# Linear attention in a fused transformer kernel: f16 high/low pairs of the local part replaced by f32 tiles, one exponential for the feature map

### What is the reference?

```python
def elu1(x): return jax.nn.elu(x) + 1.0
q, k, v = proj(w_q), proj(w_k), proj(w_v)          # 16 heads of 16, S = 512
sq, sk = elu1(q), elu1(k)
out_m = einsum('bhsd,mhde->mbhse', sq, memories)   # 4 memories
rel   = einsum('bhsd,mhd->mbhs', sq, memory_norms)
out_m = out_m / clip(rel, EPS, None)[..., None]
weights = softmax(rel.mean(axis=-1), axis=0)
mem_out = einsum('mbhse,mbh->bhse', out_m, weights)
kv_cum = cumsum(einsum('bhsd,bhse->bhsde', sk, v), axis=2)
k_cum  = cumsum(sk, axis=2)
num = einsum('bhsd,bhsde->bhse', sq, kv_cum)
den = clip(einsum('bhsd,bhsd->bhs', sq, k_cum), EPS, None)
out = g * mem_out + (1.0 - g) * num / den[..., None]
# whole layer: x += attn_a(norm x) @ w_o.T; x += ffn(norm x) (ternary weights);
#              x += attn_b(norm x) (rotary, causal softmax); x += ffn(norm x)
```

### What does the change do?

1. The local part of the loop: the high/low split of the masked products (`ah`, `al`) and of the values (`vp`) goes. The masked products stay f32 (`am`) and are multiplied with f32 values (`va`) in `local_sums`, eight matmuls that leave the sums transposed (32 rows for each head) in the bank of the products; ScalarE copies them to `lts`; two matmuls against columns of the identity turn them back and add them to the output's bank.
2. Keys are transposed in f32 straight from `sq`, in two jobs instead of three; the states are built from f32 keys and values, without the three products of parts.
3. The feature map: the projection's accumulation starts with a product of two constant rows (`lift` x `shift_row`) that adds the constant 1 (times the scale), and elu(x)+1 = max(x+1, min(exp(x), 1)) takes one exponential with a bias of -1 and one VectorE instruction.
4. On the DMA queue each transfer group gets a turn of its own, and the strings of turns of all engines are new.
5. `t6`, `skt` and `lts` lie in other parts of the shared buffers.

```diff
 SK_CHUNKS = [(0, 1), (2,)]
-            jobs += [(("PR", n + 1, k), "am", n + 2) for k in range(2)]
+            jobs += [(("PR", n + 1, k), ("am", "lts")[k], n + 2) for k in range(2)]
...
-                        G.tensor_tensor(Q.alp[:, n % 2, :, :], am[:, n % 2, :, :], Q.ahp[:, n % 2, :, :],
-                                        ALU.subtract).then_inc(s["al"], 1)
-                        A.activation(Q.ebuf[:, q % 2, :], bank_of(L1, ("PA", q))[:, :], ACT.Relu,
-                                     scale=-1 / QS).then_inc(s["e"], 1)
-                        act.wait_ge(s["e"], due(L1, "e", 2 * q + 1))
-                        A.activation(Q.ebuf[:, q % 2, :], Q.ebuf[:, q % 2, :], ACT.Exp, bias=small[:, 8:9],
-                                     scale=-1.0).then_inc(s["e"], 1)
+                        A.activation(Q.ebuf[:, q % 2, :], bank_of(L1, ("PA", q))[:, :], ACT.Exp, bias=small[:, 8:9],
+                                     scale=1 / QS).then_inc(s["e"], 1)
+                    if 1 <= n < 9:
+                        yield f"NV{n}"
+                        act.wait_ge(s["lt"], due(L1, "lt", n))
...
+                        A.activation(Q.lts[:, (n - 1) % 2, :, :].rearrange("p r s -> p (r s)"),
+                                     bank_of(L1, ("PR", n - 1, 1))[:, 0:KH * P], ACT.Copy).then_inc(s["lts"], 1)
                     if n < 8:
...
-                        A.activation(Q.ahp[:, n % 2, :, :], am[:, n % 2, :, :], ACT.Copy).then_inc(s["ah"], 1)
-                    V.scalar_tensor_tensor(Q.sq[:, q, :], bank_of(L1, ("PA", q))[:, :], 0.0, Q.ebuf[:, q % 2, :],
-                                           ALU.max, ALU.add,
+                    V.scalar_tensor_tensor(Q.sq[:, q, :], Q.ebuf[:, q % 2, :], QS, bank_of(L1, ("PA", q))[:, :],
+                                           ALU.min, ALU.max,
...
-                for j in range(2):
-                    yield f"V{j}"
...
+                    if L is L1:
...
+                        T.matmul(into[:, :], lift[:, :], shift_row[:, :], start=True, stop=False)
...
-                    for h in range(HH8):
-                        r, i = divmod(h, QH)
-                        for part, of_v in ((Q.ahp, 0), (Q.ahp, 1), (Q.alp, 0)):
-                            ins = T.matmul(local[r][:, i], part[:, n % 2, r, i * P:(i + 1) * P],
-                                           Q.vp[:, of_v, c, half * HH8 + h, :],
+                    pe.wait_ge(s["lts"], due(L1, "lts", n + 1))
+                    of_own = ident[:, :].rearrange("p (h w) -> p h w", w=32)[:, :, 0:MW]
+                    for r in range(2):
+                        ins = T.matmul(local[r], Q.lts[:, n % 2, r, :], of_own,
+                                       start=False, stop=True, skip_group_check=True)
+                def local_sums(n):
+                    half, c = divmod(n, NT)
+                    into = bank_of(L1, ("PR", n, 1))
+                    if n == 0:
+                        pe.wait_ge(s["vh"], due(L1, "vh", 2))
+                    pe.wait_ge(s["am"], due(L1, "am", n + 1))
+                    for r in range(2):
+                        for i in range(QH):
+                            at = (half * HH8 + r * QH + i) * MW
+                            ins = T.matmul(into[32 * i:32 * (i + 1), r * P:(r + 1) * P], Q.va[:, c, at:at + 32],
+                                           Q.am[:, n % 2, r, i * P:(i + 1) * P], start=True, stop=True,
+                                           skip_group_check=True)
+                    ins.then_inc(s["lt"], 1)
...
-                    for n, (part, half) in enumerate(((Q.sth, 0), (Q.stl, 0), (Q.sth, 1), (Q.stl, 1))):
-                        ins = T.transpose(into[:, :].bitcast(F16)[:, n * P:(n + 1) * P], part[:, 2 * half + 1, cols],
-                                          identh[:, :])
+                    for a, c in enumerate(chunks):
+                        for half in range(KH):
+                            at = (a * KH + half) * P
+                            ins = T.transpose(into[:, at:at + P], Q.sq[:, 2 * half + 1, c * P:(c + 1) * P], ident[:, :])
...
-                            for part, of_v in terms:
-                                for r, dims in enumerate(half_rows):
+                            for r, dims in enumerate(half_rows):
+                                at = (half * HH8 + r * QH) * MW
+                                ins = T.matmul(into[dims, c * BLK:(c + 1) * BLK], Q.skt[:, cc, half, dims],
+                                               Q.va[:, cc, at:at + BLK], start=(cc == 0), stop=(cc == c),
+                                               skip_group_check=True)
```

More of the change, by code:

```diff
@@ L60 @@
 PER1 = dict(
-    NORM, **HEADS, xin0=16, xin1=16, e=8, sk=3, skt=3, landed0=48, landed1=48,
-    ssb=2, mw=7, rrec=1, rcoef=2, st=2, bf=2, bh=2, bl=2, a=16, am=8, ah=8, al=8,
-    vl=2, om=16, clip=8, rec=8, t6=8, ot=8, oh=8, ol=8, wo=2, xres=2,
+    NORM, **HEADS, xin0=16, xin1=16, e=4, sk=2, skt=2, landed0=48, landed1=48,
+    ssb=2, mw=7, rrec=1, rcoef=2, st=2, bf=2, bh=2, bl=2, a=16, am=8, lt=8, lts=8,
+    om=8, clip=8, rec=8, t6=8, ot=8, oh=8, ol=8, wo=2, xres=2,
 )
@@ L74 @@
     "pe": (
[L75 to L78, removed]
+        "010100000100011010010100100101001000100100011011100100011101000011010010101010100101111001101011"
+        "001111100101001110010010100000011001111101011000111111110001110100010010100001100110011000101010"
+        "101100011101001011001100101001100110001010101011101010010101101011001010100001101101001001101110"
+        "0111110101111110011000110000110011110010110010111111110"
     ),
     "dve": (
-        "11w011000w10w1w011w0010010ww010w00w1w11010000w1001010w11001101010001000100010ww11111011101100100"
-        "000100010111110100010011001100101001011010101011011010101011100101010010101110111011101000000010"
-        "00111101111011001101101101"
+        "001011w01w0w00100www1011w1000ww011001w100w10011001010w1100100101000010010w111111011011w100000001"
+        "000101111101001001010011000100101101101010110110110101011100101010010011101110110101000000100101"
+        "1011110111001110011110"
     ),
     "act": (
-        "1w10w010ww1w01110001001001w00011w10w100001110100010100101001110110001110000010w01100001111101011"
-        "011010000101010100111111011100000100010111000101010101011011001010010010001011011011110011110010"
-        "110000101100011111111001101"
+        "010w100w10w0w001000ww0011w1010001100110101001101001110100011001011001011001110011110000110100100"
+        "001111110011011010000101010100111111011100000100101011010010101010011101001010010010001011010111"
+        "110011111000110000011100011111111011010"
     ),
     "pool": (
-        "w1100101001010000011101010101010w11000100000000111100111111100011011110000001101011111"
+        "w0101w0010010101011100000000000111101011111100011011110000001110011111"
     ),
     "sync": (
-        "10wwwwwwwwww0101w01001010110101"
+        "01wwwwwwwww0w000100111100w11100010000001111011110110101"
     ),
@@ L180 @@
 GAMMA_AT = 2
+SK_CHUNKS = [(0, 1), (2,)]
 def jobs1(first):
@@ L185, in jobs1 @@
     jobs += [(("PA", t), "sq", t + 1) for t in range(4)]
-    jobs += [(("V", j), "vl", j + 1) for j in range(2)]
-    jobs += [(("SK", c), "skt", c + 1) for c in range(NT - 1)]
+    jobs += [(("V", j), "vh", j + 1) for j in range(2)]
+    jobs += [(("SK", k), "skt", k + 1) for k in range(len(SK_CHUNKS))]
     jobs += [(("RM",), "mw", 3)]
@@ L300, in build @@
         shift_row = sb("shift_row", [2, S], F16)
+        lift = sb("lift", [2, P], F16)
         w_in = [sem(f"w_in{n}") for n in range(5)]
@@ L317, in build @@
         act_const = sem("act_const")
-        ONES = 22
+        ONES = 21
         GATES, MEMS, DVE_CONST, QUANT = 10, 9, 5, 7
@@ L356, in sequence @@
             Q.kst = own("kst", [P, NP, S], F16)
-            Q.vp = own("vp", [P, 2, NT, NH, MW], F16)
+            Q.va = own("va", [P, NT, NH * MW + 32 - MW])
             Q.vb = own("vb", [P, NT, NH * VB + 32 - VB])
@@ L368, in sequence @@
             Q.xn = Q.place4[:, 0:2].rearrange("p a (b f) -> p (a b) f", f=H)
-            Q.skt = Q.place3[:, 0:(NT - 1) * 2 * P].bitcast(F16).rearrange("p (c a s) -> p c a s", c=NT - 1, a=4)
+            Q.t6 = Q.place2[:, 0:4 * TERMS * P].bitcast(F32).rearrange("p (r t s) -> p r t s", r=2, t=TERMS)
+            rest = Q.place2[:, 4 * TERMS * P:4 * WIDE].bitcast(F32)
+            Q.skt = rest[:, 0:(NT - 1) * KH * P].rearrange("p (c a s) -> p c a s", c=NT - 1, a=KH)
+            Q.lts = rest[:, (NT - 1) * KH * P:(NT - 1) * KH * P + 2 * KH * P].rearrange("p (b r s) -> p b r s", b=2, r=KH)
             early = Q.place1[:, 4 * S:4 * S + 6 * BLK]
@@ L483, in chain @@
                         sp.dma_start(Q.by_row[half, which, :, 1], Q.stl[:, at, :]).then_inc(s[name], 16)
+                    yield f"RA{half}"
                     if half == 0 and Q is Q1:
@@ L491, in chain @@
```

(92 more changed lines are left out.)

50 lines of the change are left out of this document (13 added, 37 removed).

### Where does the old version spend its time?

One profiled execution on the slowest core, in us unless ns is written; L12 is line 12 of the kernel. 1 busy time (PEld: TensorE's weight loads), 2 busy tenths in 40 slices (PEclk: granted clock), 3 DMA queues, 4 the chain that ended last, 5 costly groups with the idle time before them and its releaser, 6 DMA issues.

```text
span 275.3 us, 6737 instructions; the slowest of 8 cores (271.1 to 275.3 us)
## 1 busy us (share of the span) xinstructions
PE 233.6 (85%) x2690; PEld 148.8 (54%) x2690; DVE 187.5 (68%) x422; ACT 186.8 (68%) x348; POOL 125.9 (46%) x142
## 2 busy tenths in 40 slices
PE   0699769978897899898976868997798999899896
PEld 0445657867786567554842534534334455454675
DVE  2877598479878946844869999959756136574622
ACT  1689997896856384498377444638779785489850
POOL 8303937896966576688858700000000002355530
PEclk9998995799999599999999965569999999999999
DMA  6991567760000000000457661000000000000012
GB/s 175 245 317 59 136 189 216 231 216 18 2 2 1 7 0 2 5 1 2 129 138 229 194 188 47 3 1 4 2 3 3 3 3 0 2 0 0 2 57 96
DMA packets 14998, 20.17 MB, mean 73 GB/s; under 512 B 2104, under 2 KB 12664, under 8 KB 14968
## 3 DMA queue, kind: packets, MB, share of 16 engines
q1 hardware_dynamic: 13848, 18.70, 23.2%
q10 hardware_dynamic: 1120, 1.05, 1.1%
HBM read 13.32 MB, written 6.29 MB: 71 GB/s over the span
## 4 chain that ended last, share of the span: by engine, by line
PE 33%; ACT 24%; DVE 21%; DMA 6%; POOL 6%; issue 6%; SPq 1%; ACTq 0%; POOLq 0%; DVEq 0%
DVE mxs L1120 10%; PE bank L1267 7%; PE bank L1377 6%; PE bank L1250 4%; ACT place L732 3%; DMA kst<-wall 3%; ACT place L734 3%; PE bank L1209 2%; ACT place L787 2%; PE bank L1448 2%; PE bank L1226 2%; PE bank L1323 2%; POOL place L607 2%; ACT place L756 2%; ACT place L793 2%
## 5 line engine op out<-in xcount | busy, mean ns | idle before, releaser
L1120 DVE TENSOR_REDUCE mxs<-bank 128x2 f32<-128x512 f32 (+6 forms) x70 | 49.5, 760 | 8.8 <-PE bank L1348 8.5
L842 ACT ACTIVATE place<-bank 128x512 f32<-128x512 f32 (+1 forms) x96 | 43.0, 539 | 15.5 <-PE bank L1364 15.2
L584 POOL TENSOR_TENSOR ve<-mv,epsc 128x2 f32<-128x2 f32 x16 | 3.1, 195 | 81.5 <-DVE mv L971 81.3
L645 POOL TENSOR_TENSOR place<-place 128x1024 f16<-128x1024 f32 x16 | 34.6, 2181 | 9.1 <-ACT place L793 9.0
L607 POOL TENSOR_TENSOR place<-place 128x512 f16<-128x512 f32 x22 | 26.0, 1183 | 21.2 <-ACT place L734 21.1
L1267 PE MATMUL bank<-w2q,place 128*128 128x256 f16 x256 | 29.6, 273 | 1.9 <-DVE place L1008 1.7
L1267 PEld LDWEIGHTS bank<-w2q,place 128*128 128x128 f16 x256 | 24.7, 98 | 6.9 <-DVE place L1008 2.7
L1323 PE MATMUL bank<-eyes,mask_keys 64*128 64x64 bf16 (+2 forms) x256 | 19.9, 237 | 8.6 <-ACT eyes L690 2.1
L732 ACT ACTIVATE place<-bank,b1c 128x512 f32<-128x512 f32 x32 | 22.5, 702 | 6.8 <-PE bank L1250 5.8
L1196 PE MATMUL bank<-ident,place 128*128 128x128 f32 x64 | 12.4, 330 | 12.2 <-DVE place L980 11.9
L734 ACT ACTIVATE place<-bank,b1c 128x512 f16<-128x512 f32 x32 | 22.6, 705 | 0.0
(11 more groups left out here) (158 smaller groups left out, 533.4 us busy)
## 6 DMA issues: line engine op xcount, KB each, us to landing
by_row<-place SPq DMA_DIRECT2D x16, 128.0 KB, 4.2
qst<-by_row SPq DMA_DIRECT2D x4, 512.0 KB, 4.4
kst<-by_row SPq DMA_DIRECT2D x8, 256.0 KB, 5.0
by_dim<-place SPq DMA_DIRECT2D x8, 256.0 KB, 2.4
qst<-by_dim SPq DMA_DIRECT2D x8, 192.0 KB, 3.5
kst<-by_dim SPq DMA_DIRECT2D x8, 192.0 KB, 3.8
x<-x SPq DMA_DIRECT2D x4, 256.0 KB, 4.6
f_stage<-w1t SPq DMA_DIRECT2D x1, 1024.0 KB, 9.5
```

Source lines behind the costliest of these rows:

```text
L645: G.tensor_tensor(Q.alp[:, n % 2, :, :], am[:, n % 2, :, :], Q.ahp[:, n % 2, :, :], ALU.subtract).then_inc(s["al"], 1)
L842: A.activation(Q.pf[2 * (n % PAIR_SLOTS) + r][:, S2_COL[k]:S2_COL[k] + S2_W[k]], bank_of(L2, ("S2", n, k, r))[:, 0:S2_W[k]], ACT.Exp, scal ...
L1120: ins = V.tensor_reduce(maxima[:, n // 2, lo:hi, n % 2, i], scores[:, :, Q_AT[i]:Q_AT[i] + (i + 1) * P], AX, ALU.max)
```

### How fast was the old version?

| | |
|---|---|
| time, median of 3 runs | 277.98 us (276.07 to 278.13) |
| profiled execution, span of the slowest core | 275.3 us (271.1 to 275.3 over the cores) |
| PE busy | 233.6 us, 85% |
| weight loads busy | 148.8 us, 54% |
| DVE busy | 187.5 us, 68% |
| ACT busy | 186.8 us, 68% |
| POOL busy | 125.9 us, 46% |
| chain that ended last, by engine | PE 33%, ACT 24%, DVE 21%, DMA 6%, POOL 6%, issue 6% |

### What did the forecast say?

The prediction took ScalarE to bound the stretch ahead of the loop and TensorE the stages behind it, with TensorE busy nine tenths in the loop. 278.0 less 4 (ahead) less 3 (loop) gave 271 us, range 265 to 277.

### What happened to the run time?

The kernel needs nearly the same time, 0.5% more.

| | before | after |
|---|---|---|
| time, median of 20 runs | 277.78 us (275.55 to 279.59) | 279.37 us (276.49 to 282.54) |
| ratio | | 1.005, 95% interval 1.0026 to 1.0073 |
| profiled execution, its time | | 276.49 us |
| span, mean of the eight cores | 272.8 us | 272.7 us |
| PE / DVE / ACT / POOL busy | 233.6 / 187.5 / 186.8 / 125.9 us | 238.5 / 184.8 / 169.8 / 94.0 us |

What follows compares the result with a forecast made beforehand.

Steps and rivals of the forecast that it cites:

- the last step: Stages behind the linear attention: bound by TensorE, they start earlier by the 4 and 3 us won, all kept.
- The second step that failed: Loop over chunks: TensorE's work hardly changes (0.7 us in for 0.78 us out per chunk), waits go; 3 us won.
- The first step: Ahead of the loop: ScalarE bounds; dropping eight ReLUs and shortening key copies, against added TensorE matmuls, wins 4 us.
- The way to the other side: Loop: TensorE waits for ScalarE's copy, 0.7 us per chunk uncovered, 11 us in; 282 us (slower by over 1%: 0.09).

### Why was the prediction wrong?

The prediction said 271 us; the kernel took 279.37, against 277.78 before. It summed three steps: 4 us won ahead of the loop over chunks, 3 us in the loop, and all of it carried to the end.

The main cause of the outcome is the last step, that the stages behind the linear attention are bound by TensorE and "start earlier by as much". They start 4.3 us earlier (first softmax scores at 139.4 us instead of 143.7), but take 131.2 us instead of 126.9, because the change also drew new turns for them. With only these turns put back, the new kernel took 273.85 us instead of 279.08, and with only these turns taken over, the old kernel took 1.0177 of its time (1.0126 to 1.0228). The instructions are the same in both orders. The new order makes TensorE wait more often for VectorE's maxima before it may refill a bank of scores: 13 times and 8.2 us in all on one core, instead of 7 times and 4.2 us. That is not all: over the stretch from the first scores to the end TensorE is idle 2.2 us more (19.9 instead of 17.7, means of the eight cores) and busy 2.1 us more, at a granted clock of 0.86 instead of 0.89 in its first 70 us. That the turns cause the loss is shown by both exchanges; how it divides between the waits and the clock was not tested by a run. Nor does TensorE bound the first part of these stages: from 150 to 180 us VectorE is busy 9.9, 10.0 and 9.5 of each 10 us on core 3 of the kernel before, TensorE 7.6, 6.8 and 9.1. The prediction had no term for the new strings of turns; they were in the diff, and the trace of before could not show their price. With the old turns there the time lies inside the range given, 265 to 277 us.

The second step that failed is the sizing in the loop. "Its work hardly changes" took 0.7 us per chunk for the eight f32 matmuls and the two that turn the sums back. The price of one was taken from a row of the softmax stage that counts records (64, 3.2 us), and there are two records for each f32 matmul; and the price of the two from transposes, which have one. Measured: 10.0 and 10.4 us over 16 chunks, 1.28 us per chunk, where the 24 f16 matmuls had 0.78 us. The eight were put at 0.05 us each and took 0.08; the two were put at 0.15 us each and took 0.33. These 8 us took up what was won: the waits that did vanish (TensorE idle 2.7 us of the loop instead of 7.3) and about 4 us by which the other instructions of the loop became cheaper. Most of that, by the traces, is a gain that the prediction had not reckoned with: the granted clock, 1.00 in the loop instead of 0.89 (means of the eight cores). The loop took 60.6 us, before 60.9, and not 3 us less. With the two turning matmuls in f16, everything else kept, the loop took 56.3 us and the kernel 274.13 us, so what they cost does reach the end. The Trainium skill (Perfetto Trace Analysis, Transposes) says that logical transposes should be issued as transposes and not as standard matmuls; the trace agrees, with 0.14 us for an f32 transpose of 128 columns and 0.30 us for the f32 matmul that turns 68 columns back.

The first step, that ScalarE bounds the stretch ahead of the loop and the shorter feature map wins 4 us there, was right in its size by luck and wrong in its reason. The loop began at 35.4 us instead of 39.8. But the new feature map alone, put into the old kernel, made the loop begin at 41.3 us, and the kernel was no faster (278.70 us). ScalarE then waited 7.2 us for the projections: on that stretch the chain of the slowest core had run through ScalarE, while in that of another core (core 3, projections from 13.57 to 31.7 us) TensorE led, and the eight constant matmuls (3.5 us busy) lengthen it. That another part of the change brings the loop forward is shown (with the old feature map back in the new kernel it began at 36.6 us, even at a lower clock). Which one was not tried: candidates are the turns ahead of the loop, by which ScalarE makes the masks at 33.2 us instead of 37.8 (core 3), those of the DMA queue, and the shorter copies of the keys. What the traces show is that TensorE was idle 3.3 us from 13 us to the loop in before and 0.1 us in after, at a granted clock of 0.89 and 1.00.

The way to the other side that was named, TensorE standing still for ScalarE's copy in each chunk, did not happen. TensorE waited 1.3 us in all, twice, for that copy (slowest core); for the rest the other sequence gives it work.

### What carries over to other kernels?

Where a fixed order interleaves two chains, a new order is a change of its own, with its own price in stages whose code is untouched; put the old order back for a stage, and run the new order with the old code, before the new arithmetic is judged. When a matmul is priced from a profile, divide the records by the number that the program issues: f32 matmuls had two each here, f32 transposes one. Read a chain on more than the slowest core before one engine is named as the bound of a stage, and take the engine's wait for its supplier as the test. Read the granted clock stage by stage as well: here a fuller TensorE went with a higher clock, which hid about half of what the f32 forms cost.

### What did the runs show of the hardware?

The granted clock of all eight cores had another level for all runs of some kernels. The experiments ran in two groups on one chip. In the first, the kernel before (7 runs, mean clock 0.86, 284.28 us) and the new kernel with the old feature map (4 runs, 0.85, 294.22 us) ran low, while three other kernels of the same group ran at 0.95 to 0.97; in the second, before was back at 0.94 and 277.79 us. Of the low runs one has a trace, of the new kernel with the old feature map. In it the clock of core 3 stood at 0.81 to 0.82 from 20 to 140 us, also where TensorE was 99% busy (39.5 of 40 us), and at 0.97 from 220 us on; two 512-column matmuls took 0.52 us at 31 us, where in the new kernel they take 0.43. The Trainium skill (TensorE: Matmul & The Clock Gate, Part 1: The HAM clock gate) describes a peak-current limiter that takes a die to 13/16 of the clock once three of its cores run dense matmuls, and holds it there while the load lasts; the 0.81 agrees with that level. The condition does not agree: in the profiled execution of the new kernel all eight cores had 1.00 through the loop, with TensorE busy 57.9 of 60.6 us. What set it off for these two kernels and not for the others is open. For a comparison it means that the granted clock of both sides must be read before their ratio.
